# Per-head attention transposes from DMA to TensorE, and deeper weight buffers for the projections

**Profiler page.** How to read it: one execution, slowest core, us unless ns; L and a number is a source line. 1 busy time by engine, 2 the same in 40 slices (tenths; PEclk the granted TensorE clock), 3 DMA queues, 4 the chain that set the end, 5 groups by cost and what they waited for, 6 DMA issues and landing times.

```text
span 3945.0 us, 39865 instructions; the slowest of 8 cores (3918.4 to 3945.0 us)
## 1 busy us (share of the span) xinstructions
PE 2994.5 (76%) x13212; PEld 1310.1 (33%) x13212; DVE 1258.7 (32%) x1864; ACT 1346.4 (34%) x1540; POOL 154.4 (4%) x292
## 2 busy tenths in 40 slices
PE   3488782225679999989993699722288999998998
PEld 0233330002234444434440244300033444443443
DVE  2655542224642222223333411222211222222333
ACT  1000002220036666656651000022203666665665
POOL 1000000000000000001110000000000000000111
PEclk9999995557889999999995899855599999999999
DMA  4499971116964444436653244311134444444664
GB/s 92 119 286 270 274 197 35 26 26 171 276 204 156 157 156 150 150 139 201 207 166 56 43 77 77 66 26 26 26 60 137 150 150 149 150 154 141 204 211 154
DMA packets 197770, 543.82 MB, mean 138 GB/s; under 512 B 96065, under 2 KB 96194, under 8 KB 163778
## 3 DMA queue, kind: packets, MB, share of 16 engines
q1 hardware_dynamic: 142402, 293.79, 23.0%
q0 software_dynamic: 33280, 109.07, 14.2%
q10 hardware_dynamic: 21888, 138.42, 10.6%
HBM read 583.11 MB, written 16.78 MB: 152 GB/s over the span
## 4 chain that ended last, share of the span: by engine, by line
PE 65%; SPq 17%; DMA 10%; issue 3%; DVE 3%; DVEq 1%; ACT 1%; POOL 0%; ACTq 0%; POOLq 0%
PE px L758 16%; PE px L662 16%; PE px L671 15%; PE wacc L436 15%; SPq L515 7%; SPq L506 7%; PE wacc L555 3%; DMA gpcw<-w 2%; SPq L186 2%; DMA wcst<-wq 2%; DMA wcst<-wv 2%; DMA wcst<-wk 2%; DVEq L191 1%; DVE sqb L408 1%; DMA xn<-x 1%
## 5 line engine op out<-in xcount | busy, mean ns | idle before, releaser
L436 PE MATMUL wacc<-xn,wcst 128*128 128x512 bf16 x3072 | 703.2, 392 | 176.6 <-DVE xn L411 97.2
L662 PE MATMUL px<-xn,q 128*128 128x512 bf16 x2816 | 626.5, 381 | 22.9 <-DVE q L653 22.9
L758 PE MATMUL px<-hid,q 128*128 128x512 bf16 x2816 | 613.3, 381 | 20.4 <-DVE q L744 20.4
L671 PE MATMUL px<-xn,q 128*128 128x512 bf16 x2816 | 622.1, 379 | 0.0
L653 DVE TENSOR_TENSOR q<-q,qsbt 128x2048 bf16<-128x2048 bf16 x176 | 215.7, 1225 | 907.5 <-ACT q L647 907.5
L647 ACT ACTIVATE q<-wsl,bneg 128x2048 bf16<-128x2048 f32 x176 | 352.3, 2002 | 443.6 <-PE px L671 259.2
L436 PEld LDWEIGHTS wacc<-xn,wcst 128*128 128x128 bf16 x3072 | 305.8, 100 | 576.2 <-issue 246.3
L644 ACT ACTIVATE qsbt<-wsl,bpos 128x2048 bf16<-128x2048 f32 x176 | 350.1, 1989 | 328.1 <-DMA wsl<-w 328.1
L468 PE MATMUL pS<-k_sb,q_sb 128*128 128x128 bf16 x256 | 67.1, 263 | 441.8 <-DVE tmpw L477 438.8
L662 PEld LDWEIGHTS px<-xn,q 128*128 128x128 bf16 x2816 | 276.6, 98 | 358.3 <-issue 29.2
L758 PEld LDWEIGHTS px<-hid,q 128*128 128x128 bf16 x2816 | 276.6, 98 | 357.1 <-issue 28.3
(11 more groups left out here) (61 smaller groups left out, 1353.3 us busy)
## 6 DMA issues: line engine op xcount, KB each, us to landing
gs<-w SPq DMA_DIRECT2D x88, 1024.0 KB, 11.1
wsl<-w ACTq DMA_DIRECT2D x88, 1024.0 KB, 5.3
wsl<-w SPq DMA_DIRECT2D x88, 1024.0 KB, 6.7
gpcw<-w SPq DMA_DIRECT2D x176, 256.0 KB, 14.3
w3sl<-w SPq DMA_DIRECT2D x64, 704.0 KB, 5.4
w3sl<-w ACTq DMA_DIRECT2D x64, 704.0 KB, 5.4
wcst<-wq POOLq DMA_DIRECT2D x32, 512.0 KB, 6.4
wcst<-wk POOLq DMA_DIRECT2D x32, 512.0 KB, 6.5
```

What stands on the lines that cost most here:

```text
L436: op("tensor", lambda e, b=b, i=i, n0=n0: e.matmul(out=pacc[b % 2][:, n0:n0 + NW512], lhsT=wcst[b % 2][:, i * 128:(i + 1) * 128], rhs=xn[: ...
L662: op("tensor", lambda e, j=j, i=i, n0=n0: e.matmul(out=px1[j % 2][:, n0:n0 + NW512], lhsT=q12[0][:, i * 128:(i + 1) * 128], rhs=xn[:, i, n ...
L671: op("tensor", lambda e, j=j, i=i, n0=n0: e.matmul(out=px2[j % 2][:, n0:n0 + NW512], lhsT=q12[1][:, i * 128:(i + 1) * 128], rhs=xn[:, i, n ...
L758: op("tensor", lambda e, j=j, i=i, t=t, n0=n0: e.matmul(out=px3[j % 2][:, n0:n0 + NW512], lhsT=q3sl[t % 3][:, (i % KHQ) * 128:(i % KHQ + 1 ...
```

**Old kernel.**

| what | value |
|---|---|
| time, median of 2 (range) | 3946.67 us (3945.13 to 3948.22) |
| time of the profiled execution; span of its slowest core | 3946.58 us; 3945.0 us |
| spans of the eight cores | 3918.4 to 3945.0 us |
| granted TensorE clock, mean of each core | 0.871 to 0.874 |
| busy share: TensorE, VectorE, ScalarE | 76%, 32%, 34% |
| attention's DMA transposes of `An`: first start, last start | 593.1 us, 2872.2 us |
| chain that ended last: TensorE, SyncE's queue, DMA | 65%, 17%, 10% |

**Reference program.**

```
xn = layernorm(x)                                   # [16384, 2048]
q, k, v = xn @ Wq.T, xn @ Wk.T, xn @ Wv.T           # 16 heads of 128
scores = einsum('bshd,bsgd->bshg', q, k) / sqrt(128)  # heads against heads, within one token
s = einsum('bshg,bsgd->bshd', softmax(scores), v).reshape(...) @ Wo.T
quant(w) = clip(round(w / (mean|w| + 1e-8)), -1, 1)
hidden = sigmoid(xn @ quant(w1).T) * (xn @ quant(w2).T)   # 5632 wide
out = x + s * silu(hidden @ quant(w3).T)
```

**Patch.**

1. Attention: `An` and `v` are transposed by two TensorE transposes into PSUM (`pAT`, `pVT`, two buffers each) instead of two DMA transposes; ScalarE copies `pAT` to `ATs`, VectorE copies `pVT` to `VTs`, which have two buffers each instead of four. The skew is one turn shorter.
2. Q/K/V projections: the weights go to four buffers (`pcst`, in the space of `ao_sb`) instead of two, so a load waits for the matmuls of four blocks back, not two.
3. Wo projection: four buffers (`wcstw`, in the space of `k_sb`); the first loads wait for the last scores matmul.

Other waits follow from the new places of the buffers.

```diff
-    wcst = [at(f"wcst{i}", qsb_off + i * D * 2, [128, D], BF16) for i in range(2)]
+    pcst = [at(f"pcst{i}", ao_off + i * D * 2, [128, D], BF16) for i in range(4)]
+    wcstw = [at(f"wcstw{i}", k_off + i * D * 2, [128, D], BF16) for i in range(4)]
...
-                    wl = [(sPMM, bPMM + b - 1)]
-                    if b <= 1:
+                    wl = [(sPMM, bPMM + b - 3)]
+                    if b <= 3:
                         wl.append((sLBC, LBC_FULL))
...
-                    vc = dma("gpsimd", wcst[b % 2][:], wd[j], sPCs[b % 2], wl=wl)
+                    vc = dma("gpsimd", pcst[b % 4][:], wd[j], sPCp[b % 4], wl=wl)
...
                 if 0 <= g - 3 < NG:
                     gg = g - 3
-                    wl = [(sEXP, bEXP + gg + 1)]
-                    if gg - 2 >= 0:
-                        wl.append((sATD[(gg - 2) % 4], atv[gg - 2]))
-                    waits("vector", wl)
+                    waits("vector", [(sEXP, bEXP + gg + 1), (sAT, bAT + gg - 1)])
...
                 if 0 <= g - 4 < NG:
                     gg = g - 4
-                    wl = [(sNORM, bNORM + gg + 1), (sAV, bAV + gg - 3)]
-                    waits("sync", wl)
-                    sATD[gg % 4].v += 16
-                    emit("sync", lambda eng, gg=gg, sm=sATD[gg % 4]:
-                         eng.dma_start_transpose(out=ATs[gg % 4][:], in_=An[gg % 2][:])
-                         .then_inc(sm.h, 16))
...
-                    emit("sync", lambda eng, gg=gg, sm=sVTD[gg % 4]:
-                         eng.dma_start_transpose(out=VTs[gg % 4][:], in_=v_sb[:, gg, :])
-                         .then_inc(sm.h, 16))
+                    op("tensor", lambda e, gg=gg: e.transpose(
+                        out=pAT[gg % 2][:], in_=An[gg % 2][:], identity=id_sb[:]),
+                       sm=sAT, wl=[(sNORM, bNORM + gg + 1), (sATC, bATC + gg - 1)])
+                    op("tensor", lambda e, gg=gg: e.transpose(
+                        out=pVT[gg % 2][:], in_=v_sb[:, gg, :], identity=id_sb[:]),
+                       sm=sVT, wl=[(sVTC, bVTC + gg - 1)])
+                if 0 <= g - 5 < NG:
+                    gg = g - 5
+                    op("scalar", lambda e, gg=gg: e.copy(out=ATs[gg % 2][:], in_=pAT[gg % 2][:]),
+                       sm=sATC, wl=[(sAT, bAT + gg + 1), (sAV, bAV + gg - 1)])
+                    op("vector", lambda e, gg=gg: e.tensor_copy(out=VTs[gg % 2][:], in_=pVT[gg % 2][:]),
+                       sm=sVTC, wl=[(sVT, bVT + gg + 1), (sAV, bAV + gg - 1)])
...
-                if 0 <= g - 7 < NG:
-                    gg = g - 7
+                if 0 <= g - 6 < NG:
+                    gg = g - 6
                     op("tensor", lambda e, gg=gg: e.matmul(
-                        out=pAV[gg % 2][:], lhsT=VTs[gg % 4][:], rhs=ATs[gg % 4][:],
+                        out=pAV[gg % 2][:], lhsT=VTs[gg % 2][:], rhs=ATs[gg % 2][:],
...
-                wl = [(sWMM, bWMM + j - 1)]
-                if j <= 1:
-                    wl.append((sPMM, PMM_FULL))
-                vc = dma("gpsimd", wcst[j % 2][:], d_wo[j], sPCs[j % 2], wl=wl)
+                wl = [(sWMM, bWMM + j - 3)]
+                if j <= 3:
+                    wl.append((sS, S_FULL))
+                vc = dma("gpsimd", wcstw[j % 4][:], d_wo[j], sWCp[j % 4], wl=wl)
```

More of the change, by code:

```diff
@@ L78, in build_program @@
     attws_off = sqg_off
-    attws_sz = 4096 + 128 + 64
+    attws_sz = 2 * (512 + 4 * 256) + 4 * 32
     misc_off = sqg_off + max(sqg_sz, attws_sz, 4096)
-    assert attws_sz <= max(sqg_sz, attws_sz, 4096)
     misc_sz = 512 + 256 + 64 + 64 + 512 + 6 * 32 + 6 * 32 + \
@@ L129, in build_program @@
     An = [at(f"An{i}", attws_off + 1536 + i * 256, [128, 128], BF16) for i in range(2)]
[L130 to L133, removed]
+    ATs = [at(f"ATs{i}", attws_off + 2048 + i * 256, [128, 128], BF16) for i in range(2)]
+    VTs = [at(f"VTs{i}", attws_off + 2560 + i * 256, [128, 128], BF16) for i in range(2)]
+    rs = [at(f"rs{i}", attws_off + 3072 + i * 32, [128, 1], F32) for i in range(2)]
+    rr = [at(f"rr{i}", attws_off + 3136 + i * 32, [128, 1], F32) for i in range(2)]
     mo = misc_off
@@ L159, in build_program @@
     q3sbt = [at(f"q3sbt{i}", qsb_off + i * W3C * 2, [128, W3C], BF16) for i in range(2)]
-    wcst = [at(f"wcst{i}", qsb_off + i * D * 2, [128, D], BF16) for i in range(2)]
+    pcst = [at(f"pcst{i}", ao_off + i * D * 2, [128, D], BF16) for i in range(4)]
+    wcstw = [at(f"wcstw{i}", k_off + i * D * 2, [128, D], BF16) for i in range(4)]
+    assert 4 * D * 2 <= qsz
     stv = [at(f"stv{i}", qsb_off + i * half * 4, [1, half], F32) for i in range(4)]
@@ L210, in build_program @@
     sLAP = mksem("lap")
-    sPCs = [mksem(f"pcs{i}") for i in range(2)]
+    sPCp = [mksem(f"pcp{i}") for i in range(4)]
+    sWCp = [mksem(f"wcp{i}") for i in range(4)]
     sPMM = mksem("pmm")
@@ L214, in build_program @@
     sS, sSTT, sEXP, sNORM = mksem("as"), mksem("astt"), mksem("aexp"), mksem("anorm")
-    sATD = [mksem(f"atd{i}") for i in range(4)]
-    sVTD = [mksem(f"vtd{i}") for i in range(4)]
+    sAT, sVT, sATC, sVTC = mksem("aat"), mksem("avt"), mksem("aatc"), mksem("avtc")
     sAV, sAOE = mksem("aav"), mksem("aaoe")
@@ L428, in build_program @@
                             wl.append((sQA, prev["QA"]))
-                    vc = dma("gpsimd", wcst[b % 2][:], wd[j], sPCs[b % 2], wl=wl)
-                    wl = [(sPCs[b % 2], vc), (sPEV, bPEV + b - 1)]
+                            wl.append((sRES, prev["RES"]))
+                            wl.append((sOUTs[0], prev["OUT0"]))
+                            wl.append((sOUTs[1], prev["OUT1"]))
+                            wl.append((sAOE, prev["AOE"]))
+                    vc = dma("gpsimd", pcst[b % 4][:], wd[j], sPCp[b % 4], wl=wl)
+                    wl = [(sPCp[b % 4], vc), (sPEV, bPEV + b - 1)]
                     if b == 0:
@@ L437, in build_program @@
                                 out=pacc[b % 2][:, n0:n0 + NW512],
-                                lhsT=wcst[b % 2][:, i * 128:(i + 1) * 128],
+                                lhsT=pcst[b % 4][:, i * 128:(i + 1) * 128],
                                 rhs=xn[:, i, n0:n0 + NW512],
@@ L453, in build_program @@
             pS = [ps.enter_context(nc.psum_tensor(f"pS{c}_{i}", [128, 128], F32)) for i in range(2)]
+            pAT = [ps.enter_context(nc.psum_tensor(f"pAT{c}_{i}", [128, 128], BF16)) for i in range(2)]
+            pVT = [ps.enter_context(nc.psum_tensor(f"pVT{c}_{i}", [128, 128], BF16)) for i in range(2)]
             pAV = [ps.enter_context(nc.psum_tensor(f"pAV{c}_{i}", [128, 128], F32)) for i in range(2)]
             bS, bSTT, bEXP, bNORM = sS.v, sSTT.v, sEXP.v, sNORM.v
+            bAT, bVT, bATC, bVTC = sAT.v, sVT.v, sATC.v, sVTC.v
             bAV, bAOE = sAV.v, sAOE.v
@@ L458, in build_program @@
             ISQ = float(1.0 / np.sqrt(128.0))
-            atv = {}
-            vtv = {}
-            for g in range(NG + 8):
+            for g in range(NG + 7):
                 if g < NG:
@@ L512, in build_program @@
-                    waits("sync", wl)
-                    sVTD[gg % 4].v += 16
-                    emit("sync", lambda eng, gg=gg, sm=sVTD[gg % 4]:
-                         eng.dma_start_transpose(out=VTs[gg % 4][:], in_=v_sb[:, gg, :])
-                         .then_inc(sm.h, 16))
-                    vtv[gg] = sVTD[gg % 4].v
+                    op("tensor", lambda e, gg=gg: e.transpose(
+                        out=pAT[gg % 2][:], in_=An[gg % 2][:], identity=id_sb[:]),
+                       sm=sAT, wl=[(sNORM, bNORM + gg + 1), (sATC, bATC + gg - 1)])
@@ L518, in build_program @@
+                if 0 <= g - 6 < NG:
+                    gg = g - 6
+                    op("tensor", lambda e, gg=gg: e.matmul(
+                        out=pAV[gg % 2][:], lhsT=VTs[gg % 2][:], rhs=ATs[gg % 2][:],
+                        start=True, stop=True),
+                       sm=sAV, wl=[(sATC, bATC + gg + 1), (sVTC, bVTC + gg + 1),
+                                   (sAOE, bAOE + gg - 1)])
                 if 0 <= g - 7 < NG:
                     gg = g - 7
-                    op("tensor", lambda e, gg=gg: e.matmul(
-                        out=pAV[gg % 2][:], lhsT=VTs[gg % 4][:], rhs=ATs[gg % 4][:],
-                        start=True, stop=True),
-                       sm=sAV, wl=[(sATD[gg % 4], atv[gg]), (sVTD[gg % 4], vtv[gg]),
-                                   (sAOE, bAOE + gg - 1)])
@@ L525, in build_program @@
-                if 0 <= g - 8 < NG:
-                    gg = g - 8
                     wl = [(sAV, bAV + gg + 1)]
@@ L536, in build_program @@
                        sm=sAOE, wl=wl)
-            S_FULL, AOE_FULL = sS.v, sAOE.v
-            AV_FULL = sAV.v
-            EXP_FULL, NORM_FULL = sEXP.v, sNORM.v
+            S_FULL, VT_FULL, AOE_FULL = sS.v, sVT.v, sAOE.v
+            EXP_FULL, NORM_FULL, AT_FULL, AV_FULL = sEXP.v, sNORM.v, sAT.v, sAV.v
         with contextlib.ExitStack() as ps:
@@ L544, in build_program @@
```

(22 more changed lines are left out.)

**Effect.** Run time went down by 11.4%.

| | before | after |
|---|---|---|
| time, median | 3946 us | 3496 us (3494.6 to 3498.1) |
| ratio after to before, 95% interval | | 0.8859 [0.8847, 0.887] |
| profiled execution: time; span of its slowest core | 3946.58; 3945.0 us | 3494.77; 3493.2 us |
| granted TensorE clock, mean of each core | 0.871 to 0.874 | 0.917 to 0.923 |
| Q/K/V projections, chunk one: first to last weight load | 446.7 us | 435.8 us |

(Runs in which one die showed a lower granted clock are left out of every time in this document.) The kernel became 11.4% faster. Of the 451.8 us by which the profiled span fell, 221.7 + 222.8 = 444.5 us are attention and 10.9 us the projections of chunk one. The forecast of 3604 us had the side and the place right, and was 108 us too high.

A forecast was written before the change was run, and what follows sets the result against it. Attention was taken as bound by SyncE's transpose queue, 2.55 us a turn, falling to 1.25 us: 3946.7 - 333 (256 turns) - 10 (buffers' head start) = 3604 us, 8 times in 10 between 3550 and 3680.

The forecast's parts named there:

- the side and the place: Side: faster by over 2%, chance 0.96; place: attention, 333 us of gain by taking SyncE's transpose queue off the path.
- this cause and this place: Attention waits for SyncE's queue, issuing two DMA transposes (1.18 and 1.12 us) per group, round every 2.55 us.
- the turn afterwards: Attention after the change: a turn lasts as long as the busiest engine needs with handoffs, estimated 1.25 us.
- 2.55 us from one stretch of the timeline: Attention before the change: SyncE's queue comes round every 2.55 us (701.62 to 704.17), 653 us over 256 groups.
- a head start: Deeper weight buffers: little gain, as chunk one's projections have DMA share 1.00 and bytes stay the same; 10 us taken.
- The Wo stage of chunk one: Wo projection in chunk one: claimed to stay bound by the w3 loads.
- The strongest rival: Attention: handoffs lock engines together, 3.4 us a turn, 218 us more, 4165 us; slower by over 2% had chance 0.02.

**Why the prediction was right in kind and wrong in size.**

**What made the kernel faster, and is shown.** Attention was paced by SyncE's queue, which carried two DMA transposes for each of 256 groups, one after the other: a turn lasted 2.50 us. With both transposes on TensorE a turn lasts 0.846 us, and attention fell from 337 to 115 us in each chunk: 444.5 of the 451.8 us that the span lost. With the transposes changed alone, and the weight buffers left at two, the kernel took 3515 us, 0.8884 of the time before; with everything 0.8859. That it was the queue and not the round trip of `An` was tested: with only the transpose of `v` back on the queue, which no engine has to produce inside the loop, the queue ran without a gap at 1.24 us a transpose, and the turn went up to 1.28 and 1.255 us, half of the 2.50 of two transposes; that kernel took 3624.6 us. The forecast named this cause and this place.

**The step that failed: the turn afterwards.** The forecast held that a turn would last as long as the busiest engine needs with handoffs. It took VectorE's operations at the durations of their records, 0.96 us, ScalarE's 0.99, TensorE's 1.06 and more, and went up to 1.25 us for handoffs and weight loads. The mechanism was right and the size was not. Measured were 0.846 us; 256 x (1.25 - 0.846) = 103 us, nearly all of the 108 us by which 3604 missed 3496. Two things were wrong in it.

- Records on one engine overlap. VectorE's four operations have records of 0.93 us together, but start 0.21, 0.23, 0.17 and 0.18 us apart, 0.79 us a turn. ScalarE's have 1.04 us and start 0.78 us apart. TensorE's four, at 0.26 to 0.27 us each and 1.05 together, come 0.12, 0.24, 0.13 and 0.34 us apart, 0.83 us a turn. What an engine can sustain is read from start to start. With the copy of `pAT` put on VectorE as a fifth operation, VectorE came round in 0.95 us and the turn was 0.98 us, where the sum of the records gives 1.13.
- The handoffs cost little. Every wait in the loop is for a step of the turn before, as the forecast said, but it then still added 0.2 to 0.3 us for them. The turn of 0.846 us stands 0.055 us above VectorE's 0.79 and about 0.02 above TensorE's 0.83, and in 90 us of attention the profile counts 1.2 us in which TensorE waited for another engine (chunk one, 590 to 680), and none in chunk two (2320 to 2410).

The trace before had the overlap of VectorE in it: a normalization of 0.25 us started at 700.40, and the next operation 0.18 us later:

```profile
700.40 0.25 DVE L497 TENSOR_SCALAR An<-Ab,rr 128x128 bf16<-128x128 bf16 x1
700.58 0.29 DVE L477 SCALAR_TENSOR_TENSOR tmpw<-pS,mask_sb 128x128 f32<-128x128 f32 x1
```

The Trainium skill, Perfetto Trace Analysis, section "Optimizing Scalar/DVE Operations", says that "profiled instruction latency is about twice" the time for which an operation's data access keeps the engine busy, since the write-acknowledgement half overlaps with the next instruction. The trace agrees in kind: starts 0.17 to 0.18 us apart after records of 0.23 to 0.26 us.

**The smaller errors.** The forecast took 2.55 us from one stretch of the timeline for the turn before; over a whole chunk it is 2.50, which is 12 us too much gain. Against that, it left out the start and the end of attention, outside the 127 turns: 337.1 - 317.7 = 19.4 us before and 115.4 - 107.3 = 8.1 us after in chunk one, 19.6 and 7.6 in chunk two, 23 us gained.

**What it had right.** The deeper buffers were put at 10 us for a head start, on the ground that the DMA engines were already full in chunk one. The projections of chunk one went from 446.7 to 435.8 us, those of chunk two only from 334.8 to 332.9. Four slabs instead of two were indeed issued ahead of the first stage, at 93 us; that the 10.9 us come from this was not tested, so the agreement in size may be luck. TensorE's 75.5 us of waits for weights did not vanish but became 74.4 us of waits for VectorE, whose sums of |w1| and |w2| now waited 152.9 us for their slabs instead of none. With the buffers changed alone one run took 3945.4 us beside 3951.1 to 3960.3 us of the kernel before on the same chip. The Wo stage of chunk one was expected to stay as it was, and went from 211.6 to 215.1 us.

**The strongest rival**, that the double-buffered handoffs lock the engines together at 3.4 us a turn, did not come about: the turn lasted 0.846 us, and VectorE and ScalarE have next to no gap between their operations.

**What stays open.** The trace points to TensorE as the engine that paces the new turn: in either of those stretches no round of it is under 0.82 us and it hardly ever waits, while VectorE and ScalarE come round in 0.78 us where they can. No run shortened TensorE's part, so this is read from the trace and not tested. Nor is it shown why TensorE's rounds take 0.82 us and more. Its steps of 0.12, 0.24, 0.13 and 0.34 us go with the number of semaphore waits that the program has before the next operation, one, two, one and three, which may be the reason or chance. That the transpose of `An` alone on the queue would give the same turn as that of `v` was not tried either.

**What to carry to other kernels.**

A chain of waits that names a DMA queue with back-to-back issues of over a microsecond names a serial resource: count its issues per turn of the loop, and that is the turn, however idle the compute engines look. To forecast the turn after it is taken away, add up for each engine the start-to-start distances, as far as the trace shows them, and not the durations; take the largest sum (here TensorE's 0.83 us for a turn of 0.846), and in a loop skewed by one turn add next to nothing for handoffs. More buffers for one stream gain little where the DMA share is already 1.0: follow which other stream will be late.

**What was not expected of the hardware.**

- TensorE's granted clock stayed at 0.50, the level of 1.2 GHz, in attention after the change, though its records cover 22.08 of 25.00 us in the window from 650 us; before, with 5.04 us busy in the same window, it was 0.50 as well. The mean clock of a core rose from about 0.872 to 0.920, and the stretch at 0.50 that attention makes became some 222 us shorter in each chunk. Whether a higher clock would have shortened the turn is not shown; TensorE's round was the longest of the three engines.
- A 128x128 transpose in bf16 took 1.24 us of SyncE's queue, and on TensorE a record of 0.265 us, with the next operation starting 0.12 to 0.13 us after its start. The Trainium skill, VectorE: DVE Perf Modes, section "The three transpose paths", gives 1309 ns for the DMA and 390 ns for TensorE: close to the first, and above what this trace has for the second.
- Four weight loads of 1 MB, issued together beside the last DMA transposes, went with late transposes. With only the transpose of `v` on the queue TensorE then waited up to 6.29 us for one, and with the buffers changed alone 8.06 us, where a transpose lands in 2.3 us as a rule. The two halves of the change met here: without the move to TensorE, attention was 8.5 us longer in chunk one with the earlier Wo loads.
- VectorE paused for 0.23 to 0.43 us about once in 47 of its operations throughout attention, on whichever operation came next, with four operations a turn and, once in about 46, with five. For most of them in the change the profile names no other engine that it waited for, and no run shows the reason. In the change none of TensorE's rounds grew past 0.97 us across these pauses (590 to 680 us); with the fifth operation, where VectorE is the slowest, they lift its mean round from 0.955 to 0.99 us.
